# An MLP over two halves of the tokens, with the transposed weights kept in HBM between the halves

### What does this kernel compute?

```python
def _L0_ffn_ref(x, W_g, W_u, W_d):
    xq = activation_quant(rms_norm(x))
    g = jax.nn.silu(ternary_matmul(xq, W_g))     # x @ sign(w).T
    u = ternary_matmul(xq, W_u)
    return ternary_matmul(g * u, W_d)

x = _layernorm(x + _L0_attn_ref(x, ...), axis=-1)
x = _layernorm(x + _L0_ffn_ref(x, W_g, W_u, W_d), axis=-1)
```

### What was edited?

The loop over the 8 groups is put inside a loop over two halves of the tokens (`th`). In the first half the weights are loaded, signed and transposed as before, and each transposed block is also written to a new HBM tensor from GpSimd's queue. In the second half the blocks are read back from there by DMAs that ScalarE's queue issues. `acc` and the product buffer `pgr` hold half as many tokens; `pgr` and the PSUM banks of gate and up alternate between groups or blocks. The last norm follows each half, with single buffers, and the barrier before it is gone. In the attention part, the copies of the k, q and v projections out of PSUM move from ScalarE to VectorE.

```diff
+    wgT_hbm = nc.dram_tensor("wgT_hbm", [8, 8, 128, H * 128], BF16).ap()
+    wuT_hbm = nc.dram_tensor("wuT_hbm", [8, 8, 128, H * 128], BF16).ap()
+    wdT_hbm = nc.dram_tensor("wdT_hbm", [8, 4, 128, 8 * 512], BF16).ap()
...
-                p.op(AC, lambda e, half=half, r2=r2, b=2 * r2 + half: e.copy(
+                p.op(DV, lambda e, half=half, r2=r2, b=2 * r2 + half: e.tensor_copy(
                     kqf[r2][:, half * 512:(half + 1) * 512], PS[b][:, :]),
...
-                p.op(AC, lambda e, tt=tt, js=js, bank=bank: e.copy(
+                p.op(DV, lambda e, tt=tt, js=js, bank=bank: e.tensor_copy(
                     vtm_v[:, tt, js * 512:(js + 1) * 512], PS[bank][:, :]),
...
-        acc = sb(sAcc, "acc", 8 * D, F32)
+        acc = sb(sAcc, "acc", 4 * D, F32)
-        gsb = [sb(sS6, "gsb0", T, F32)] * 2
-        pgr = sb(sS6, "pgr", 8 * T, BF16)
+        gsb = [sb(sS6, f"gsb{i}", 512, F32) for i in range(2)]
+        pgr = [sb(sS6, f"pgr{i}", 8 * 512, BF16) for i in range(2)]
...
+        def ring_prep(rg_, rc, th):
             rr = rc % 2
+            if th == 0:
+                if rc % 2 == 0:
+                    rows = slice(rg_ * 1024 + rc * 128, rg_ * 1024 + (rc + 2) * 128)
+                    for (wname, wi, sgi) in (("wg", 0, 0), ("wu", 2, 1)):
+                        dma_pg(wrow[wi][:, :].rearrange("p (a d) -> p a d", d=D),
+                               W[wname][rows, :].rearrange("(a p) d -> p a d", p=128),
+                               writes=[wrow_b[wi]])
+                        p.op(AC, lambda e, wi=wi, sgi=sgi: e.sign(sgn[sgi][:, :], wrow[wi][:, :]),
+                             reads=[wrow_b[wi]], writes=[sgn_b[sgi]])
+                for (ring, ring_b, sgi, cache, cb) in (
+                        (ringg, rg_b, 0, wgT_hbm, wgc_b), (ringu, ru_b, 1, wuT_hbm, wuc_b)):
+                    rv = ring[rr][:, :].rearrange("p (d j) -> p d j", j=128)
+                    dma_tr(rv, sgn[sgi][:, (rc % 2) * D:(rc % 2 + 1) * D],
+                           reads=[sgn_b[sgi]], writes=[ring_b[rr]])
+                    dma_pg(cache[rg_, rc], ring[rr][:, :], reads=[ring_b[rr]],
+                           writes=[cb[rg_ * 8 + rc]])
+            else:
+                dma_ds(ringg[rr][:, :], wgT_hbm[rg_, rc], reads=[wgc_b[rg_ * 8 + rc]],
+                       writes=[rg_b[rr]])
+                dma_ds(ringu[rr][:, :], wuT_hbm[rg_, rc], reads=[wuc_b[rg_ * 8 + rc]],
+                       writes=[ru_b[rr]])
+
+        def wd_prep(rg_, os_, th):
+            so = os_ % 2
+            wdT_v = wdT[so][:, :].rearrange("p (rt o) -> p rt o", o=512)
+            if th == 0:
                 for op_ in range(2):
...
+                dma_pg(wdT_hbm[rg_, os_], wdT[so][:, :], reads=[wdT_b[so]],
+                       writes=[wdc_b[rg_ * 4 + os_]])
+            else:
+                dma_ds(wdT[so][:, :], wdT_hbm[rg_, os_], reads=[wdc_b[rg_ * 4 + os_]],
+                       writes=[wdT_b[so]])
+            return wdT_v
+
+        for th in range(2):
+            ring_prep(0, 0, th)
+            ring_prep(0, 1, th)
+            for rg_ in range(8):
+                par = rg_ % 2
+                pgr_v = pgr[par][:, :].rearrange("p (rt t) -> p rt t", t=512)
+                for rc in range(8):
+                    rr = rc % 2
+                    gbank, ubank = rr, 2 + rr
...
+                            xq_v[:, dt, th * 512:(th + 1) * 512],
...
+                    if ng_ < 8:
+                        ring_prep(ng_, nc_, th)
+                for os_ in range(4):
+                    wdT_v = wd_prep(rg_, os_, th)
+                    so = os_ % 2
+                    for tl in range(4):
+                        tt = th * 4 + tl
+                        bank = 4 + tl
...
+            for tl in range(4):
+                tt = th * 4 + tl
+                dma_pg(yr2[:, :], y_hbm[tt * 128:(tt + 1) * 128, :],
+                       reads=[yhbm_t[tt]], writes=[yr2_b])
...
+                dma_pg(out[tt * 128:(tt + 1) * 128, :], outr[:, :], reads=[outr_b])
```

More of the change, by code:

```diff
@@ L707, in build_nc @@
         wdT = [sb(sS6, f"wdT{i}", 8 * 512, BF16) for i in range(2)]
+        yr2 = sb(sS6, "yr2", D, F32)
+        u2b = sb(sS6, "u2b", D, F32)
+        outr = sb(sS6, "outr", D, F32)
+        srt8 = [sb(sS6, f"srt8_{i}", 1, F32) for i in range(2)]
+        rst8 = [sb(sS6, f"rst8_{i}", 1, F32) for i in range(2)]
         rg_b = [gb("ringg0"), gb("ringg1")]
         ru_b = [gb("ringu0"), gb("ringu1")]
-        gsb_b = [gb("gsb0"), gb("gsb0")]
-        pgr_b = [gb(f"pgr{i}") for i in range(8)]
+        gsb_b = [gb("gsb0"), gb("gsb1")]
+        pgr_b = [[gb(f"pgr{par}_{rc}") for rc in range(8)] for par in range(2)]
         sgn_b = [gb("sgn0"), gb("sgn1")]
@@ L715, in build_nc @@
         wdT_b = [gb("wdT0"), gb("wdT1")]
-        acc_b = [gb(f"acc{i}") for i in range(8)]
+        acc_b = [gb(f"acc{i}") for i in range(4)]
+        yr2_b, u2b_b, outr_b = gb("yr2"), gb("u2b"), gb("outr")
+        srt8_b = [gb("srt8_0"), gb("srt8_1")]
+        rst8_b = [gb("rst8_0"), gb("rst8_1")]
+        wgc_b = [gb(f"wgc{i}") for i in range(64)]
+        wuc_b = [gb(f"wuc{i}") for i in range(64)]
+        wdc_b = [gb(f"wdc{i}") for i in range(32)]
         acc_v = acc[:, :].rearrange("p (tt o) -> p tt o", o=D)
-        pgr_v = pgr[:, :].rearrange("p (rt t) -> p rt t", t=T)
@@ L720, in ring_prep @@
-        def ring_prep(rg_, rc):
+        def ring_prep(rg_, rc, th):
             rr = rc % 2
[L722 to L768, removed]
@@ new lines, in wd_prep @@
+            return wdT_v
[8 more added lines that the diff above has]
+                    gbank, ubank = rr, 2 + rr
+                    for (bank, ring, ring_b) in ((gbank, ringg, rg_b), (ubank, ringu, ru_b)):
+                        rv = ring[rr][:, :].rearrange("p (d j) -> p d j", j=128)
+                        fns = [lambda e, dt=dt, bank=bank, rv=rv, th=th: e.matmul(
+                            PS[bank][:, :], rv[:, dt, :],
+                            xq_v[:, dt, th * 512:(th + 1) * 512],
+                            start=(dt == 0), stop=(dt == 15)) for dt in range(16)]
+                        p.op(PE, fns, reads=[ring_b[rr]] + xq_t[th * 4:(th + 1) * 4],
+                             writes=[psb[bank]])
+                    p.op(AC, lambda e, rr=rr, gbank=gbank: e.activation(
+                        gsb[rr][:, :], PS[gbank][:, :], AF.Silu),
+                        reads=[psb[gbank]], writes=[gsb_b[rr]])
+                    p.op(DV, lambda e, rr=rr, rc=rc, ubank=ubank, pgr_v=pgr_v: e.tensor_tensor(
+                        pgr_v[:, rc, :], PS[ubank][:, :], gsb[rr][:, :], op=ALU.mult),
+                        reads=[psb[ubank], gsb_b[rr]], writes=[pgr_b[par][rc]])
+                    nc_, ng_ = rc + 2, rg_
+                    if nc_ >= 8:
+                        nc_, ng_ = nc_ - 8, rg_ + 1
+                    if ng_ < 8:
[6 more added lines that the diff above has]
+                        bank = 4 + tl
+                        fns = [lambda e, rt=rt, tl=tl, bank=bank, wdT_v=wdT_v, pgr_v=pgr_v:
+                               e.matmul(
+                            PS[bank][:, :], pgr_v[:, rt, tl * 128:(tl + 1) * 128],
+                            wdT_v[:, rt, :], start=(rt == 0), stop=(rt == 7)) for rt in range(8)]
+                        p.op(PE, fns, reads=[wdT_b[so]] + pgr_b[par], writes=[psb[bank]])
+                        if rg_ == 0:
+                            p.op(DV, lambda e, bank=bank, tl=tl, os_=os_: e.tensor_copy(
+                                acc_v[:, tl, os_ * 512:(os_ + 1) * 512], PS[bank][:, :]),
+                                reads=[psb[bank]], writes=[acc_b[tl]])
+                        else:
+                            p.op(DV, lambda e, bank=bank, tl=tl, os_=os_: e.tensor_tensor(
+                                acc_v[:, tl, os_ * 512:(os_ + 1) * 512], PS[bank][:, :],
+                                acc_v[:, tl, os_ * 512:(os_ + 1) * 512], op=ALU.add),
+                                reads=[psb[bank], acc_b[tl]], writes=[acc_b[tl]])
+            for tl in range(4):
+                tt = th * 4 + tl
+                dma_pg(yr2[:, :], y_hbm[tt * 128:(tt + 1) * 128, :],
+                       reads=[yhbm_t[tt]], writes=[yr2_b])
+                p.op(DV, lambda e, tl=tl: e.tensor_tensor(
+                    u2b[:, :], acc_v[:, tl, :], yr2[:, :], op=ALU.add),
+                    reads=[acc_b[tl], yr2_b], writes=[u2b_b])
+                r = tl % 2
+                bn_, mv_ = (bnst, mv) if r == 0 else (bnst2, mv2)
+                bnb_, mvb_ = (gb("bnst"), gb("mv")) if r == 0 else (gb("bnst2"), gb("mv2"))
+                for i in range(4):
+                    p.op(DV, lambda e, i=i, bn_=bn_: e.bn_stats(
+                        bn_[:, i * 6:(i + 1) * 6], u2b[:, i * 512:(i + 1) * 512]),
+                        reads=[u2b_b], writes=[bnb_])
+                p.op(DV, lambda e, bn_=bn_, mv_=mv_: e.bn_aggr(mv_[:, :], bn_[:, :]),
```

(29 more changed lines are left out.)

### What did one profiled run look like?

One profiled execution on the slowest core, in us unless ns is written; L12 is line 12 of the kernel. 1 busy time (PEld: TensorE's weight loads), 2 busy tenths in 40 slices (PEclk: granted clock), 3 DMA queues, 4 the chain that ended last, 5 costly groups with the idle time before them and its releaser, 6 DMA issues.

```text
span 4678.0 us, 36525 instructions; the slowest of 8 cores (4595.8 to 4678.0 us)
## 1 busy us (share of the span) xinstructions
PE 2846.7 (61%) x12480; PEld 1248.5 (27%) x12480; DVE 862.2 (18%) x1802; ACT 862.4 (18%) x1283; POOL 172.2 (4%) x269
## 2 busy tenths in 40 slices
PE   0556467837773788833262037878696878696960
PEld 0222223313331233311121013333242333242420
DVE  0000200020002000155125620211011111111124
ACT  0111011101110112234101223221222122222210
POOL 1000000000000000000010000000000000000000
PEclk9888788958895899955586568989898989898985
DMA  5666531061116113410651168586868685858543
GB/s 98 131 140 137 108 76 45 32 128 56 41 52 129 45 36 68 86 23 14 112 114 62 54 105 134 96 133 89 123 103 119 98 132 93 136 95 129 99 84 122
DMA packets 768148, 430.48 MB, mean 92 GB/s; under 512 B 707552, under 2 KB 707552, under 8 KB 762848
## 3 DMA queue, kind: packets, MB, share of 16 engines
q0 software_dynamic: 57504, 201.48, 23.3%
q1 hardware_dynamic: 701824, 176.34, 22.1%
q10 hardware_dynamic: 8640, 50.34, 3.1%
HBM read 369.36 MB, written 33.55 MB: 86 GB/s over the span
## 4 chain that ended last, share of the span: by engine, by line
DMA 42%; PE 38%; DVE 8%; issue 5%; ACT 5%; SPq 2%; DVEq 0%; POOL 0%; ACTq 0%; POOLq 0%
PE ps L290 12%; DMA wdT<-wdsg 11%; PE ps L341 10%; PE ps L744 8%; DMA ringg<-sgn 6%; PE ps L788 5%; DMA ringu<-sgn 5%; DMA wTh<-wkT_hbm 3%; DMA xrow<-xkv 2%; DMA xres<-xkv 2%; SPq L200 2%; DMA xbf<-xrow 2%; DMA wvT<-wrow 1%; DMA wrow<-wk 1%; DMA ktm<-k2fm 1%
## 5 line engine op out<-in xcount | busy, mean ns | idle before, releaser
L290 PE MATMUL ps<-xbf,wTh 128*128 128x512 bf16 x2560 | 640.6, 414 | 371.3 <-DMA wTh<-wrow 233.1
L788 PE MATMUL ps<-wdT,pgr 128*128 128x512 bf16 x2048 | 484.9, 401 | 312.1 <-DMA wdT<-wdsg 311.9
L744 PE MATMUL ps<-xq_fm,ringg 128*128 128x512 bf16 x2048 | 468.2, 382 | 282.8 <-DMA ringg<-sgn 282.8
L744 PE MATMUL ps<-xq_fm,ringu 128*128 128x512 bf16 x2048 | 482.0, 390 | 59.2 <-DMA ringu<-sgn 59.2
L290 PEld LDWEIGHTS ps<-xbf,wTh 128*128 128x128 bf16 x2560 | 268.5, 105 | 725.3 <-issue 478.9
L341 PE MATMUL ps<-wvT,xbf 128*128 128x512 bf16 x2048 | 459.8, 388 | 0.0
L317 DVE SCALAR_TENSOR_TENSOR k2fm<-ps,c_bk,t1s 128x512 bf16<-128x512 f32 x128 | 96.1, 751 | 1580.0 <-ACT t1s L314 1520.6
L788 PEld LDWEIGHTS ps<-wdT,pgr 128*128 128x128 bf16 x2048 | 207.7, 102 | 589.3 <-issue 376.0
L744 PEld LDWEIGHTS ps<-xq_fm,ringg 128*128 128x128 bf16 x2048 | 201.4, 98 | 529.2 <-issue 291.3
L300 ACT CAST kqf<-ps 128x512 bf16<-128x512 f32 x160 | 93.6, 585 | 1152.3 <-DMA wTh<-wkT_hbm 768.7
L744 PEld LDWEIGHTS ps<-xq_fm,ringu 128*128 128x128 bf16 x2048 | 203.9, 100 | 318.6 <-issue 91.6
(11 more groups left out here) (96 smaller groups left out, 1370.9 us busy)
## 6 DMA issues: line engine op xcount, KB each, us to landing
wrow<-wg POOLq DMA_DIRECT2D x32, 1024.0 KB, 10.0
wrow<-wu POOLq DMA_DIRECT2D x32, 1024.0 KB, 9.5
wds<-wd POOLq DMA_DIRECT2D x64, 512.0 KB, 5.9
wTh<-wkT_hbm ACTq DMA_DIRECT2D x48, 512.0 KB, 3.3
wvT<-wvT_hbm ACTq DMA_DIRECT2D x12, 2048.0 KB, 8.7
xrow<-xkv POOLq DMA_DIRECT2D x16, 1024.0 KB, 8.5
wrow<-wk POOLq DMA_DIRECT2D x8, 1024.0 KB, 11.6
wkT_hbm<-wTh POOLq DMA_DIRECT2D x16, 512.0 KB, 4.6
```

The costliest lines, as they stand in the source:

```text
L290: fns = [lambda e, dt=dt, bank=bank, half=half, wTv=wTv: e.matmul(PS[bank][:, :], wTv[:, dt, :], xbf_v[:, dt, half * 512:(half + 1) * 512] ...
L744: fns = [lambda e, dt=dt, half=half, bank=bank, rv=rv: e.matmul(PS[bank][:, :], rv[:, dt, :], xq_v[:, dt, half * 512:(half + 1) * 512], st ...
L788: fns = [lambda e, rt=rt, tt=tt, bank=bank, wdT_v=wdT_v: e.matmul(PS[bank][:, :], pgr_v[:, rt, tt * 128:(tt + 1) * 128], wdT_v[:, rt, :], ...
```

### What were the times without the change?

| what | value |
|---|---|
| time, median of 2 runs | 4705.67 us (4701.21 to 4710.14) |
| the profiled execution's own time | 4679.54 us |
| its span, slowest core | 4678.0 us (cores: 4595.8 to 4678.0) |
| mean granted TensorE clock | 0.808 on the slowest core |
| TensorE busy (matmuls) | 2846.7 us, 61% |
| VectorE / ScalarE busy | 862.2 / 862.4 us, 18% each |
| chain that ended last | DMA 42%, PE 38%, DVE 8% |
| HBM read / written | 369.36 / 33.55 MB |

### What was expected?

It took a first pass bound by GpSimd's serial chain of loads, transposes and stores, then a second pass: 4706 − 1785 + 2176 + 800 − 30 = 5867 us, predicted as 5870, range 5450 to 6200.

### What happened to the run time?

New time over old: 1.272, so slower.

The changed kernel takes 5937.69 us (median of 11 runs) against 4669.72 us before (10 runs): a ratio of 1.272, 95% interval 1.2667 to 1.2772. In the profiled execution the span is 5937.1 us on core 0, against 4678.0 us on core 5 before.

The account below looks back on a forecast made before the run.

Parts of the forecast that it names:

- The mechanism: First pass: GpSimd's in-order queue makes loads, transposes and stores a serial chain, 2176 us; the second pass adds 800 us.
- One large term: First pass over the weights: eight groups of (4 × 40 + 4 × 28), 2176 us.
- The rival: First pass: prefetch survives and only DMA throughput counts; the low end of the range, 5450 us; no separate chance given.
- the sum: Gate/up pair, first pass: loads 20 us, sign 3.6, four transposes at least 4.8 each, store about 1; 44, overlap makes 40.
- that 1: First pass, end of a gate/up pair: about 1 us for the store.
- its sum: Block of wd, first pass: load 5.9 us, sign 1.9, four transposes of 4.8, and 1; together 28.
- The other terms: Second pass 800 us; copies moved to VectorE give back about 30; final normalisation about as long; 4706 − 1785 outside the MLP.
- The strongest way to the other side: Both passes: loads run ahead, transposes finish early, each costs only 697 us of matmuls; 4315 us; 2% to over 2% faster.

### Why was the prediction right?

Predicted were 5870 us, in a range of 5450 to 6200, and a slowdown with 95%; measured were 5937.69 us. The mechanism held. One large term was too small, and others partly made up for it.

**The main cause.** Two costs of about equal size make the kernel 1259 us slower by the two profiles.

- Going through the weights twice. Preparing them (load, sign, transpose) takes nearly the same time for half of the tokens as for all: with the stores left out, the first pass took 1626 us against 1775 us for the whole MLP before, and with half of its matmuls left out as well it still took 1587 us. So halving TensorE's work saved 149 us, and the norm of the first half and the second pass added 815 us.
- Storing the transposed blocks. Leaving the stores out shortened the first pass by 719 us, from 2345 to 1626.

149 saved, 815 and 719 added, 53 won in attention and 73 at the end make 1259.

**How the stores cost so much.** The prediction said that GpSimd's queue, working in order, would turn loads, transposes and stores into one serial chain. That was right: GpSimd stood 1514 of the first pass's 2345 us at stores whose transposes had not landed. With the same stores issued behind the next block's loads, the first pass fell by 442 us to 1903, and with every store kept at its place and its wait but cut to a sixteenth, it fell by only 311 us, to 2034. The rival, that only DMA throughput counts, explains the smaller part. Alone, the two remedies give 442 + 311 = 753 us, close to the 719 of having no stores. The split is not exact: in the run with the later stores those of wd still waited 279 us for their transposes, and transposes waited 145 us for stores that held the ring buffers. A part of the chain is the helper's and not the order's: it lets GpSimd issue the second load of a pair only when the first has landed, and SyncE a transpose only when the one before it has landed.

**The step that was mis-sized** is the first pass: 2345 us in place of 2176. A pair of gate/up blocks was put at 40 us and took 47.1; a block of wd at 28 and took 25.4. In the pair the two loads and the second sign took 22.0 us (3076.20 to 3098.16), a little less than the 23.6 of the sum. The three transposes left after that took 21.5 us, 7.2 each, where the sum had 4.8 as a minimum. It had taken that from transposes of blocks half as large and had not let the stores run beside them: with stores of a sixteenth the same three took 15.0 us, 5.0 each. Over the whole first pass the median from issue to landing was 7.4 us for gate blocks and 5.2 us for up blocks beside whole stores, and 4.8 and 4.7 us beside small ones. The last store and its queue took 3.6 us, not 1; no row stood behind that 1, and the page of the profile before has a store of the same size, `wkT_hbm<-wTh`, at 4.6 us to landing. Transposes are issued by SyncE and stores by GpSimd, but they share the DMA engines. The Trainium skill, page "DMA: Bandwidth & Descriptors", section "Issuing engines are not separate DMA queues", says that DMAs from different issuing engines run on the same 16 DMA engines and interleave; the 7.2 us beside whole stores and the 5.0 us beside small ones agree.

That a block of wd came out near its sum was luck. The sum had one load of 5.9 us, one sign and four transposes of 4.8 us. In the block read, two loads one after the other took 14.0 us from the store before them, the second sign 1.9 us, and what was left of the transposes 9.5 us: two of the four had begun beside the second load and its sign.

**The other terms.** The second pass was put at 800 us; from its first matmul at 5120.6 to the norm's start at 5872 it took 751, so about 50 less: matmuls kept TensorE busy for 683 us where 697 had been put, and it waited 57 us for down blocks where 100 had been put. The norm after the first half held TensorE for 64 us, and the last one took 65, together 129 against 138 before: about the same, as forecast. Copies moved from ScalarE to VectorE were put at 30 us. The first gate matmul starts at 2694 to 2706 us on the eight cores, against 2752 to 2763 before: 57 us earlier. No run moved the copies alone, but nothing else in the change touches that part. So 169 us too little for the first pass was met by 49 too much for the second, 9 for the norms, 23 for the copies and 18 in the time before and its MLP (4706 and 1785 us put in, 4678 and 1775 in the profile): the sum came out 70 us low, 5867 against 5937.

**The strongest way to the other side**, loads running ahead and each pass costing only its matmuls, for 4315 us, was never near. With the stores moved behind the loads the signs still waited 690 us for loads; only with the stores left out did the loads run ahead, and even then the first pass took 1626 us, not 697: the wait for transposes that the profile before showed in its down projection was not caused by TensorE holding buffers. The transposes themselves set that pace. Without stores the signs waited 754 us for transposes that free their output buffers and 48 us for loads. SyncE, which issues the next transpose only when the last has landed, waited for a sign in only 155 of the 1626 us, and the profile shows no wait of it for a matmul.

**What stays open.** With the stores left out, no run made the transposes shorter or let two be under way at once, so what the 1626 us could fall to is not shown. Nor was a store from another queue tried. The same page of the Trainium skill, section "SWDGE vs HWDGE vs iDMA", says that a cast needs GpSimd while plain copies may be issued from SyncE or ScalarE; here the loads cast and the stores do not, but no run shows what that would give.

### What carries over to other kernels?

Before splitting the moving side of a matmul to save on-chip space, ask what sets the pace of each pass: where the preparation of the stationary side does, half of the rows take nearly the whole time (1626 of 1775 us here), and the second pass is added on top. A store that waits for its data should not stand ahead of the next load in an in-order queue: moving it behind the load, with the same bytes, gave 442 us. Size a transfer in the company it will have, not alone.

### What did the runs show of the hardware?

The transposes' time depends on what else the DMA engines carry: in one pair of blocks 7.2 us each beside whole stores and 5.0 us beside small ones, for the same 512 KB. With no stores, but beside loads that run ahead, the median was 7.5 us for gate blocks and 5.5 us for up blocks.

The granted clock was lower where TensorE idled more: a mean of 0.89 in the MLP before (busy 78%), 0.69 in the first pass (36%) and 0.93 in the stretch with the second pass (84%), between the two levels of 1.2 and 2.4 GHz. With the stores left out, a low clock cost the first pass next to nothing: with half the matmuls and a clock of 0.63 in place of 0.74, it was 39 us shorter.

Reading one block of each matrix from HBM again and again was no faster than reading different ones: a 512 KB read landed after 3.3 us (median) with the stores left out, and after 3.4 us with the stores moved, where every block was different.
